# A GNN layer's first stage: the sort's second pass begins at block step 47 in place of 50

### What is the reference?

```python
h = jnp.maximum(_layernorm(x, axis=-1), 0.0)

def _resmlp(x, w1, b1, w2, b2, wout):
    h = x + jnp.dot(_silu(jnp.dot(_silu(x), w1) + b1), w2) + b2
    return jnp.dot(_silu(h), wout)

# _L0_gnn_ref(h, rbf, pij, dij, ..., idx_i=src, idx_j=dst)
gs = jnp.dot(rbf, w_rs)
gp = jnp.dot(rbf, w_rp)[:, None, :] * pij[:, :, None]
gd = jnp.dot(rbf, w_rd)[:, None, :] * dij[:, :, None]
xx = _resmlp(x, res_w1[0], ...)
xs = _resmlp(x, res_w1[1], ...)[idx_j]     # xp, xd: the same with weights 2 and 3
s = xx + jax.ops.segment_sum(gs * xs, idx_i, num_segments=n)
p = jax.ops.segment_sum(gp * xp[:, None, :], idx_i, num_segments=n)
d = jax.ops.segment_sum(gd * xd[:, None, :], idx_i, num_segments=n)
pa, pb = jnp.split(jnp.dot(p, w_pp), 2, axis=-1)
da, db = jnp.split(jnp.dot(d, w_pd), 2, axis=-1)
y = s + (pa * pb).sum(-2) + (da * db).sum(-2)
out = x + _resmlp(y, res_w1[4], ...)
```

### What does the change do?

The second pass's one-hots begin at step 47 (before: 50), its base counts come at step 55 (58), and its first chunk at step 57 (60). The chunks' steps are now written into a table per pass, with the same spacing of 5 steps for 2 chunks. The loops over the steps may run past the last block if the table does; here the last chunk is at step 57 + 32 = 89, so `LAST` is 98 and the loops keep their length.

```diff
-            def __init__(self, n, onehots, bases, chunks, dram):
-                self.n, self.onehots, self.bases, self.chunks, self.dram = n, onehots, bases, chunks, dram
+            def __init__(self, n, onehots, bases, chunk_steps, dram):
+                self.n, self.onehots, self.bases, self.chunk_steps, self.dram = n, onehots, bases, chunk_steps, dram
...
             def chunk(self, k, lag=0):
 
-                for c in range(CHUNKS):
-                    if self.chunks + 5 * c // 2 + lag == k:
-                        return c
-                return None
+                return self.chunk_steps.index(k - lag) if k - lag in self.chunk_steps else None
...
-            passes = (Pass(0, 0, 8, 10, by_low), Pass(1, 50, 58, 60, by_src))
+            chunk_steps = ([10 + 5 * c // 2 for c in range(CHUNKS)],
+                           [57 + 5 * c // 2 for c in range(CHUNKS)])
+            assert all(len(steps) == CHUNKS for steps in chunk_steps)
+            passes = (Pass(0, 0, 8, chunk_steps[0], by_low), Pass(1, 47, 55, chunk_steps[1], by_src))
+            LAST = max(NB, chunk_steps[1][-1] + 2)
...
-                    for k in range(NB):
+                    for k in range(LAST):
...
-                    for k in range(NB + 3):
+                    for k in range(max(NB + 3, LAST)):
...
                         for ps in passes:
-                            if k == ps.chunks:
+                            if k == ps.chunk_steps[0]:
```

### What did one profiled run look like?

How to read it: one execution, slowest core, us unless ns; L and a number is a source line. 1 busy time by engine, 2 the same in 40 slices (tenths; PEclk the granted TensorE clock), 3 DMA queues, 4 the chain that set the end, 5 groups by cost and what they waited for, 6 DMA issues and landing times. The chain is left out here.

```text
span 1217.3 us, 23446 instructions
## 1 busy us (share of the span) xinstructions
PE 1125.1 (92%) x6914; PEld 765.5 (63%) x6914; DVE 682.3 (56%) x2449; ACT 769.3 (63%) x1443; POOL 465.0 (38%) x427
## 2 busy tenths in 40 slices
PE   3999996999996499999999999999749999999998
PEld 2676774667774266666666766666516666666665
DVE  9999994989991255655565565565331222222222
ACT  3799996799896256556556556556206666666665
POOL 3047774037776425565565565564410000000000
PEclk9999998999998699999999999999879999999999
DMA  8488887467754213333333333334317888888885
GB/s 248 151 267 253 254 253 260 139 231 250 252 192 140 40 23 58 55 49 55 58 47 55 59 45 55 59 47 86 52 35 228 263 266 250 263 254 262 253 261 202
DMA packets 163705, 190.88 MB, mean 157 GB/s; under 512 B 58864, under 2 KB 83288, under 8 KB 163353
## 3 DMA queue, kind: packets, MB, share of 16 engines
q1 hardware_dynamic: 125224, 144.45, 40.1%
q0 software_dynamic: 24272, 19.56, 10.3%
q10 hardware_dynamic: 14112, 25.70, 5.5%
HBM read 93.19 MB, written 96.44 MB: 156 GB/s over the span
## 5 line engine op out<-in xcount | busy, mean ns | idle before, releaser
L1128 POOL DMA_INDIRECT node_sums<-rowout,row_i x100 | 157.8, 1578 | 191.1 <-ACT rowout L1363 168.2
L890 DVE TENSOR_TENSOR rowout<-bank,xin 128x512 f32<-128x512 f32 x98 | 67.8, 691 | 248.4 <-PE bank L968 248.4
L1165 DVE SCALAR_TENSOR_TENSOR h<-bank,b_sb,hT 128x512 f32<-128x512 f32 x75 | 56.3, 751 | 141.6 <-PE bank L1423 141.6
L968 PEld LDWEIGHTS bank<-wo_sb,s 128*128 128x128 f32 x784 | 102.8, 191 | 47.8 <-issue 47.8
L814 PEld LDWEIGHTS bank<-wo_sb,s 128*128 128x128 f32 x784 | 102.8, 191 | 47.5 <-issue 47.5
L425 POOL DMA_INDIRECT edges_by_src<-pay,rank_i x98 | 97.6, 996 | 88.0 <-DVE rank_i L624 57.8
L709 ACT ACTIVATE xn<-xin,nbias,rnorm 128x128 f32<-128x128 f32 x230 | 109.2, 491 | 29.5 <-DVE nbias L543 29.4
L425 POOL DMA_INDIRECT edges_by_low<-pay,rank_i x98 | 98.5, 1005 | 74.7 <-DVE rank_i L624 45.5
L72 POOL DMA_INDIRECT yin<-node_h,er x100 | 96.7, 967 | 44.7 <-issue 29.9
L968 PE MATMUL bank<-wo_sb,s 128*128 128x128 f32 x784 | 103.5, 275 | 0.9 <-DVE rowout L890 0.9
L814 PE MATMUL bank<-wo_sb,s 128*128 128x128 f32 x784 | 103.5, 275 | 0.8 <-ACT rowout L746 0.8
(11 more groups left out here) (194 smaller groups left out, 2368.3 us busy)
## 6 DMA issues: line engine op xcount, KB each, us to landing
xin<-in_x_dram SPq DMA_DIRECT2D x196, 256.0 KB, 3.7
node_h<-xn SPq DMA_DIRECT2D x98, 256.0 KB, 2.8
node_sums<-rowout SPq DMA_DIRECT2D x98, 256.0 KB
yin<-node_sums SPq DMA_DIRECT2D x98, 256.0 KB, 3.9
out_dram<-rowout ACTq DMA_DIRECT2D x98, 256.0 KB, 3.8
border_sums_by_tile<-border_sums SPq DMA_DIRECT2D x25, 256.0 KB, 2.0
pay<-edges_by_low POOLq DMA_DIRECT2D x1, 2058.0 KB, 8.8
rb<-edges_by_src SPq DMA_DIRECT2D x25, 64.0 KB, 2.3
```

The lines of the kernel that those rows point to most:

```text
L968: last = nc.tensor.matmul(BANK_O[:, j * P:(j + 1) * P], s3[:, s, j * P:(j + 1) * P], wo_sb[:, m, :], start=True, stop=True)
L1128: nc.gpsimd.indirect_dma_start(out=ysum, out_offset=bass.IndirectOffsetOnAxis(ap=row_i[:, t % 2, j:j + 1], axis=0), in_=urow[:, t % 2, j, ...
```

### How long did it take before?

| | |
|---|---|
| time, median of 3 runs | 1218.14 us (1217.94 to 1218.68) |
| the profiled execution's own time | 1219.12 us |
| its span in the profile | 1217.3 us |
| busy in the span: PE / ACT / DVE / POOL | 92% / 63% / 56% / 38% |
| PE busy in the first stage, 100 to 200 us | 100.0 of 100 us |
| PE busy, 200 to 215 us | 1.6 of 15 us |
| PE busy, 260 to 350 us | 90.0 of 90 us |
| last block's result in SBUF | 387.1 us |
| first matmul of the second stage | 407.7 us |

### What was predicted before the run?

The prediction took the first stage's end as the bound: SyncE's edge loads wait for the MLP's last store and the landed scatters. 1218.1 + 6.7 (later loads) - 1.0 (lighter traffic, normalised blocks) = 1223.8 us, range 1220.0 to 1227.0 us.

### Did it help?

Change in run time: +0.52%.

The kernel after takes 1225.13 us (median of 8 runs, 1223.77 to 1225.63), the kernel before 1218.69 us (median of 8, 1217.35 to 1219.66): a ratio of 1.0052, 95% interval 1.0041 to 1.0063, or 6.4 us more. The two profiled executions have spans of 1217.3 and 1223.6 us, 6.3 us apart.

What follows compares the result with a forecast made beforehand.

Steps and rivals of the forecast that it cites:

- The start at step 47 moves nothing of the sort forward: Sort's second pass: read-back hangs on 98 GpSimd scatters, 1.27 us each, left alone; its scatters stay at 261.0 to 387.8 us.
- wait about 10 us longer: VectorE before the second pass: reaches its read-back wait three steps sooner, waits about 10 us longer, still wakes at 211.4 us.
- The three blocks come back at the end: Node MLP, end of first stage: TensorE halts at step 48, not 51; three blocks at 3.05 us each, last at 395.7 us.
- The edge loads go out at about 396.8 us: SyncE's program, end of first stage: loads at about 396.8 in place of 390.1 us, +6.7 us passed on whole.
- One microsecond off: Around TensorE's halt: 1 us subtracted for less traffic during the read-back and blocks 48 to 51 already normalised.
- The rival: First stage: read-back some 3 us sooner, MLP catches up, scatters end last, 1217 us; chances faster 0.06, within 0.2% 0.12.
- the two chains: End of first stage: MLP's last store and sort's last scatters; SyncE issues the next stage's edge loads only after both.

### Why was the prediction right?

The main cause of the 6.4 us: the earlier start halted TensorE three blocks earlier, while the sort had nothing to work on yet (TensorE stood still for 20.9 us in place of 13.3), and the three blocks came back at the end of the stage, where SyncE issues the second stage's edge loads only after the last block's store. The loads went out at 396.8 in place of 390.1 us, 6.7 us later, and with them alone moved ahead of the last stores the changed kernel took 1218.1 us in place of 1225.1.

The forecast was 1223.8 us, 1220.0 to 1227.0; measured were 1225.13 us. The chain of causes was right, and one term of the sum missed. Step by step:

- The start at step 47 moves nothing of the sort forward, since the first pass's rows aren't back. Held: the scatters of the second pass began at 261.3 us (261.0 before) and ended at 387.6 (387.8). Two sizes in it were off. VectorE was forecast to wait about 10 us longer for those rows and to wake at 211.4 us all the same; it waited 5.4 us longer (22.2 against 16.8) and woke at 209.7. It came only 7.1 us sooner (at 187.5 against 194.6 us), and the read-back of the rows landed 1.8 us sooner. SyncE issued none of the blocks' transfers between 195 and 216 us, where it had issued seven before. That this is why the read-back came sooner is argued and wasn't tested by itself.

  The 1.8 us didn't reach the scatters: from VectorE's wake-up to the first chunk's ranks it took 50.7 us after and 48.6 us before. Of the 2.1 us more, 0.7 passed before VectorE's first pick for that chunk, for which it waited for TensorE (44.0 us from the wake-up, 43.3 before), and 1.4 between that pick and the ranks (6.7 against 5.3 us). There 17 of the 20 small operations of a layernorm batch (`lnt` to `nbias`) stand between the picks and ahead of the ranks, in place of 11 before:

```profile
255.08 0.17 DVE L503 TENSOR_TENSOR lnt<-lnt 128x16 f32<-128x16 f32 x1
...
257.98 0.42 DVE L614 SCALAR_TENSOR_TENSOR picked<-bank,onehot 128x256 bf16<-128x256 f32 x1
...
260.26 0.17 DVE L544 SCALAR_TENSOR_TENSOR nbias<-means,rnorm 128x16 f32<-128x16 f32 x1
260.36 0.16 DVE L625 SCALAR_TENSOR_TENSOR rank_i<-rank_f,corr 128x7 int32<-128x7 f32 x1
```

  That these operations took the 1.4 us is read from the order of the instructions and wasn't tested by itself. It doesn't bear on the time, as the scatters no longer end the stage.

- The three blocks come back at the end at 3.05 us each, 9.2 us. Measured: 8.9 us (last result at 395.35 against 386.49 us).
- The edge loads go out at about 396.8 us and everything behind them moves with them. Held: 396.80 us, and the second stage's first matmul 6.8 us later. That the figure was hit so closely is partly luck: the last result came 0.35 us ahead of the 395.7 us in the forecast, and the loads followed it by 1.45 us in place of 1.1.
- One microsecond off, for the lighter DMA traffic during the read-back and for blocks already normalised when TensorE wakes. This was the step that missed: the blocks' end shows only 0.3 us of it. TensorE did wake 1.8 us sooner. Before:

```profile
215.12 3.17 PE L756 MATMUL bank<-onehot,ident_h 128*128 128x256 bf16 x14 [13.27 <-DVE onehot L597]
218.08 1.10 PE L807 MATMUL quad<-s,w_sb 128*128 128x512 f32 x2
...
220.10 0.58 ACT L746 COPY rowout<-bank 128x512 f32<-128x512 f32 x1 [0.20 <-PE bank L814]
```

  After:

```profile
213.34 3.17 PE L757 MATMUL bank<-onehot,ident_h 128*128 128x256 bf16 x14 [20.89 <-DVE onehot L598]
216.30 1.82 PE L808 MATMUL quad<-s,w_sb 128*128 128x512 f32 x2
...
219.05 0.59 ACT L747 COPY rowout<-bank 128x512 f32<-128x512 f32 x1 [0.20 <-PE bank L815]
```

  The first block behind the halt came only 1.05 us sooner. In both kernels TensorE restarts at a granted clock of 0.50 (the 1.2 GHz level), and the full level was back at about the same time: the granted clock between 217 and 218 us was 0.50 before and 0.55 after, between 218 and 219 us 0.89 and 1.00. So the sooner start ran at the lower level, and the first two of the block's matmuls took 1.82 us in place of 1.10. The blocks already normalised gave nothing that shows: six block intervals behind the halt took 27.5 us in both kernels (219.05 to 246.51 us after, 220.10 to 247.57 before). Most of the rest went at two places where VectorE was behind:

```profile
343.88 0.94 PE L770 MATMUL bank<-onehot,ident_h 128*128 128x256 bf16 x7 [0.31 <-DVE picked L614]
...
368.89 0.49 ACT L710 ACTIVATE xn<-xin,nbias,rnorm 128x128 f32<-128x128 f32 x1 [0.53 <-DVE nbias L544]
```

  The block results around them are 4.28 and 3.54 us apart, where such steps took 3.81 and 3.05 elsewhere. Up to 340 us the blocks kept their lead of 1.1 us (340.11 us, against 341.24 for the block three further on before), and 0.3 us of it reached the end. Without the microsecond the sum would have been 1224.8 us, on a base of 1218.1 us that lay 0.6 us under the median of 8 runs of the kernel before (1218.7).

- The rival, that the read-back lands some 3 us sooner, the blocks catch up and the scatters end last again, at 1217 us: the read-back landed 1.8 us sooner, the blocks made up only 0.3 of their 9.2 us, and the last result came 7.8 us behind the last scatter's issue.

That the two chains trade places between step 50 and 47 is shown by the four starts (the row of step 50 is the kernel before, the others are the changed kernel with other step numbers; the events are those of one profiled execution each):

| start of the second pass | TensorE's halt | last scatter issued | last result | edge loads | median |
|---|---|---|---|---|---|
| 53 | 6.9 us | 390.0 us | 381.3 us | 392.4 us | 1218.5 us |
| 50 (before) | 13.3 us | 387.8 us | 386.5 us | 390.1 us | 1218.7 us |
| 47 (the change) | 20.9 us | 387.6 us | 395.4 us | 396.8 us | 1225.1 us |
| 44 | 29.2 us | 386.9 us | 403.6 us | 405.1 us | 1232.6 us |

In the first two rows the loads follow the last scatter's issue by about 2.3 us, in the last two the last result by 1.4 us. The profiled execution with the start at 53 took 1220.65 us, 2.1 us over its median, and its scatters and loads may stand that much later than in a typical one.

### What carries over to other kernels?

Before a piece of work is started earlier, look at what its first instruction waits for: where that wait is already there, an earlier place in an in-order program only makes the engine idle sooner, and pushes other work behind. Where two chains end a stage, the time follows the later one only: work out the end of both, for the change and for its opposite; here three steps later gave 0 us and three steps earlier cost 6.4. And look at what an issuing queue does last: loads that the next stage needs should not stand behind stores that it doesn't need.

### What was unexpected of the hardware?

- The read-back of 2058 KB, from its issue to its landing, took 8.8 us before and 8.4 us in the kernel before with the edge loads moved; 8.0 to 8.2 us in the three kernels with the blocks halted at step 47 or 44; and 10.9 us with the start at step 53. Between 195 and 216 us SyncE's queue had 7 or 8 block transfers of 256 KB in those two, at most one with the start at 47 or 44, and 18 with the start at 53. That fits a sentence of the Trainium skill, "DMA: Bandwidth & Descriptors", section "Issuing engines are not separate DMA queues": DMAs of different issuing engines run on the same 16 DMA engines and interleave. The read-back is issued by GpSimd and the blocks' transfers by SyncE. The step from 8.1 to 8.4 or 8.8 us is small and rests on five single executions, and the 10.9 us on one that was itself 2.1 us over its kernel's median.
- Between the stages there is a stretch that hardly changed in any kernel: from the start of GpSimd's fourth gather, the last before the stage change, to the second stage's first matmul it was 9.64 or 9.65 us in all six (398.02 to 407.67 before, 404.83 to 414.48 after, 400.11 to 409.76 with the start at 53, 412.78 to 422.43 at 44). So what moves the gathers moves the second stage one to one, as it did here. What fills it wasn't looked into.
- TensorE's granted clock was 0.50 (the 1.2 GHz level) from 391 to 415 us before the change and from 399 to 419 us after it. In both kernels the second stage's first matmuls ran at that level: the first four took 1.09 us in both. So the shorter idle time (19.2 in place of 21.2 us) brought no faster restart.
